# The combining exponential between the halves of the logits' copies, and a fold that waits for the next subtraction

**Trace summary.** One profiled execution on the slowest core, in us unless ns is written; L12 is line 12 of the kernel. 1 busy time (PEld: TensorE's weight loads), 2 busy tenths in 40 slices (PEclk: granted clock), 3 DMA queues, 4 the chain that ended last, 5 costly groups with the idle time before them and its releaser, 6 DMA issues. The chain is left out here.

```text
span 1567.7 us, 22309 instructions
## 1 busy us (share of the span) xinstructions
PE 1174.7 (75%) x8632; PEld 796.5 (51%) x8632; DVE 936.1 (60%) x1534; ACT 579.9 (37%) x1156; POOL 690.7 (44%) x607
## 2 busy tenths in 40 slices
PE   4145779967688688688888886788878768857865
PEld 3123648855465577444555553733333337635554
DVE  3775943324765111367999995359889949355222
ACT  3013122313377244322444444145566540225221
POOL 0026512332353366152656665139777828030163
PEclk8566999987889799899999998589899978968898
DMA  5901020011000455203000000001111228010242
GB/s 175 370 17 38 1 69 18 26 43 37 1 32 26 135 175 167 82 2 134 2 2 2 2 2 2 1 25 56 81 81 79 83 85 346 35 31 3 68 131 91
DMA packets 49580, 107.98 MB, mean 69 GB/s; under 512 B 6147, under 2 KB 35715, under 8 KB 44326
## 3 DMA queue, kind: packets, MB, share of 16 engines
q1 hardware_dynamic: 38838, 74.65, 13.5%
q0 software_dynamic: 10640, 31.93, 6.0%
HBM read 75.92 MB, written 40.32 MB: 74 GB/s over the span
## 5 line engine op out<-in xcount | busy, mean ns | idle before, releaser
L2147 ACT ACTIVATE work<-banks 128x384 f32<-128x384 f32 x256 | 104.9, 496 | 115.3 <-PE banks L2102 115.3
L493 POOL DMA_INDIRECT slots<-work,slot_of x80 | 78.2, 978 | 146.9 <-SPq L523 68.9
L2182 DVE TENSOR_REDUCE work<-banks 128x3 f32<-128x384 f32 x256 | 124.5, 550 | 23.1 <-PE banks L2079 22.2
L1471 PE MATMUL banks<-work 128*128 128x256 f32 x296 | 78.2, 411 | 39.6 <-DMA work<-in_l_rows,work 39.6
L2169 DVE SCALAR_TENSOR_TENSOR work<-work,const 128x512 f32<-128x512 f32 x128 | 96.1, 792 | 8.7 <-ACT work L2147 8.7
L2208 POOL TENSOR_TENSOR work<-big_b,const 128x256 f32<-128x256 f32 x64 | 51.0, 801 | 100.8 <-PE banks L2102 100.8
L1559 POOL DMA_INDIRECT choice_out<-work x74 | 71.7, 969 | 46.5 <-DVE work L1535 26.0
L2689 POOL TENSOR_TENSOR work<-work 128x2048 f32<-128x2048 f32 x16 | 72.7, 4546 | 25.6 <-DVE work L2655 25.6
L1471 PEld LDWEIGHTS banks<-work 128*128 128x128 f32 x296 | 57.1, 203 | 52.7 <-issue 29.9
L1276 DVE TENSOR_TENSOR work<-work,banks 128x384 f32<-128x384 f32 x64 | 31.2, 488 | 88.2 <-PE banks L1211 76.1
L1288 POOL DMA_INDIRECT choice_out<-work x40 | 38.4, 959 | 93.5 <-DVE work L1268 83.7
(11 more groups left out here) (436 smaller groups left out, 3130.6 us busy)
## 6 DMA issues: line engine op xcount, KB each, us to landing
combine<-big_b SPq DMA_DIRECT2D x16, 1024.0 KB, 3.8
big_a<-combine SPq DMA_DIRECT2D x12, 1024.0 KB, 7.1
work<-choice_out SPq DMA_DIRECT2D x20, 256.0 KB, 4.4
work<-slots SPq DMA_DIRECT2D x37, 130.0 KB, 3.4
big_a<-in_expert_w SPq DMA_DIRECT2D x1, 4096.0 KB, 14.8
big_b<-combine SPq DMA_DIRECT2D x4, 1024.0 KB, 6.0
slots<-in_empty SPq DMA_DIRECT2D x1, 2990.0 KB, 29.0
slots<-in_empty SPq DMA_DIRECT2D x1, 2600.0 KB, 10.6
```

Source lines behind the costliest of these rows:

```text
L493: return pool.indirect_dma_start(core.dram[f"slots{layer}"], bass.IndirectOffsetOnAxis(ap=core.slot_of[:, n:n + 1], axis=0), core.rows_sen ...
L1471: pe.matmul(pair(m)[:, h, :], lhsT=w1[:, m % RING, h, :], rhs=x_t[:, m % 2, :], start=True, stop=True).then_inc(in_ready, 1)
L2147: act.activation(pt[:, w % P_RING, g, :], ps[:, banks_of["turned", n], 0:W3], ACT.Exp).then_inc(exp_ready, 1)
L2182: dve.tensor_reduce(m[:, j, g, :], ps[:, banks_of["score", n], 0:W3].rearrange("p (a k) -> p a k", a=3), AX.X, ALU.max, negate=True).then_ ...
```

**Old kernel.**

| what | value |
|---|---|
| time, median of 3 (lowest to highest) | 1566.56 us (1563.55 to 1572.72) |
| the profiled execution's own time; its span | 1569.54 us; 1567.7 us |
| busy over the whole span: PE, DVE, ACT, POOL | 75%, 60%, 37%, 44% |
| VectorE in the stage, 16 of each: slot maxima L2651 | 58.0 us, 3624 ns each |
| subtraction L2655 | 38.5 us, 2405 ns each |
| expert maxima L2645 | 36.4 us, 2275 ns each |
| sum of experts L2664 | 36.4 us, 2272 ns each |
| sum of the fold L2675 | 31.5 us, 1971 ns each |
| reciprocals L2666 | 8.8 us, 553 ns each |
| GpSimd in the stage, 16 of each: shift L2689, multiplication L2695, fold L2700 | 4546, 3643, 2888 ns each |
| ScalarE in the stage: 64 copies of logits L2590, 16 dispatching exponentials L2594, 16 combining ones L2598, 64 copies of turned blocks L2606 | 597, 1924, 1903, 602 ns each |

**Computes.**

```python
logits = (jnp.einsum('tzd,ed->tze', x, phi_w) + phi_b).reshape(t, z, n, p)
D = jax.nn.softmax(logits, axis=3)
C = jax.nn.softmax(logits, axis=2)
X_tilde = jnp.einsum('tznp,tzd->npd', D, x)
...
Y = jnp.einsum('tznp,npH->tzH', C, Y_tilde)
```

**Modification.** ScalarE's copies of the next logits are split in two halves of two parts each, and the combining exponential of block n goes between them. GpSimd's fold of block n waits in addition for VectorE's subtraction of block n+1.

```diff
-            def store(m):
-                for c in range(NC):
+            def store(m, parts=range(NC)):
+                for c in parts:
                     n = m * NC + c + 1
                     act.wait_ge(logit_ready, n)
...
             for n in range(BLK):
                 if n + 2 < BLK:
-                    store(n + 2)
+                    store(n + 2, range(NC // 2))
+                exp_combine(n)
+                if n + 2 < BLK:
+                    store(n + 2, range(NC // 2, NC))
                 if n % TB == 0 and n > 0:
                     widen(n // TB - 1)
-                exp_combine(n)
                 store_turned(n)
...
                 pool.wait_ge(e2_ready, n + 1)
+                if n + 1 < BLK:
+                    pool.wait_ge(d1_ready, n + 2)
                 if n >= 1:
                     pool.wait_ge(s2_ready, n)
                 e = logit[:, n % RING]
```

**After the run.** New time over old: 0.9936, so faster.

The kernel takes 1559.38 us after the change (median of 13 runs, 1555.09 to 1567.20) against 1569.82 us before (median of 13 runs). The ratio is 0.9936 with a 95% interval of 0.9918 to 0.9954: about 10 us faster, between 7 and 13.

A forecast was written before the change was run, and what follows sets the result against it. VectorE was to set the pace of the stage from about 1029 to 1265 us once the exponential moved. The gain, 14.1 - 2.5 - 1 = 10.6 us, passed on whole, gave 1556 us, between 1549 and 1564.

The forecast's parts named there:

- The earlier start: Combining exponential, 1.90 us long, was to start after ScalarE's second copy of the next logits, about 2.7 us earlier.
- The 12.3 us: Cycle of TensorE's logits, ScalarE's copies and exponential was to fall from 14.95 to about 12.3 us, below VectorE's.
- VectorE's own need: VectorE's six operations in the stage from about 1029 to 1265 us were put at 13.1 to 13.3 us a block.
- The new wait: Fold waiting for VectorE's subtraction was to make VectorE wait 0.1 to 0.2 us a block, 2 to 3 in all.
- 20.2 us of idle time: VectorE's idle time before the fold's sum (14.1 us) and the next sum of experts (6.1 us); 14 us can go.
- The last block's idle: About 6 us of VectorE's idle time, where multiplication and fold have nothing beside them, was to stay.
- The 1 us for the start: A deduction of 1 us from the stage's gain, taken off for the start.
- The other side: GpSimd's and ScalarE's loop lengthens past VectorE's by 1 us a block, ending at 1576 us; chance of slower 0.05.

**Why the prediction was right in its time, and off in three of its terms.**

**Main cause.** The kernel became 10 us faster because the loop of TensorE and ScalarE no longer sets the pace of this stage. Before, ScalarE took the combining exponential only after four copies that came every 1.37 us as TensorE made the logits, and TensorE waited 2.5 us for that exponential before it could turn the block. At full clock that made 13.4 us a block against VectorE's 12.85, and 15 to 16.2 us where the clock was granted at 0.86 to 0.87 and the turning and adding took longer. With the exponential moved alone, the stage took 214.8 us instead of 227.0. With the fold's wait alone it took 227.7. With the old order but TensorE's four short bias matmuls left out, it took 215.1, though VectorE, GpSimd and ScalarE did the same work.

**Where the time was.** With the exponential moved alone, 8.6 of the 12.1 us that the stage got shorter lie in four blocks: 61.0 us before, with the clock granted at 0.86 to 0.87 and the turning at 2.50 to 3.68 us instead of 1.97, and 52.4 us with the exponential moved. (The kernel with the fold's wait alone had four such blocks too, of 15.0 to 15.2 us.) The lower clock still comes: with the whole change one turning took 3.47 us (at 1188.78 us), and the block around it took 13.13 us like the others. So in these executions most of the gain is that a slow TensorE no longer delays VectorE. Whether the shorter waits of TensorE also made slow stretches rarer isn't shown.

**The loop, and where it waits.** The prediction read the loop from one block, in which the exponential came 6.08 us after the first logits' matmul and the next block's logits 14.95 us after it, and that reading held. It said the exponential would start behind the second copy, 2.7 us earlier, and that the loop would take 12.3 us. The earlier start missed: ScalarE sits ready and waits another 2.04 us for GpSimd's subtraction, and the exponential starts 5.48 us after the first logits' matmul (1106.17 - 1100.69), 0.6 us sooner than before. The 12.3 us were never seen, as the loop now comes round with VectorE, every 13.1 us. The prediction itself put the end of that subtraction some 7 us after VectorE's, and it came 6.99 us after it (1106.14 against 1099.15), so it held the number that rules the earlier start out. The late start costs nothing, since GpSimd's subtraction follows VectorE's own pace: with the exponential moved alone, VectorE waited only in the last two blocks. VectorE's own need, put at 13.1 to 13.3 us a block by adding up its operations, was 12.85 us: most of them start some 0.1 us before the one ahead of them ends.

**The new wait was under-priced.** It was to cost 0.1 to 0.2 us a block, 2 to 3 us in all. With the wait a plain block takes 13.14 us and without it 12.87, 0.27 us a block, and the stages of the two kernels with the exponential moved differ by 4.0 us. The fold starts 0.14 us after the subtraction, runs 2.37 us, and another 0.02 us pass until the sum starts, 2.53 us in all from the subtraction's end; without the wait the sum starts 2.26 us after it. What the prediction left out is the handover of 0.14 us and that the next maxima start 0.08 us before the subtraction ends.

**Why the wait does not pay.** A fold that starts beside the subtraction takes 4.42 us instead of 2.37, so it looks slow, but it has made nearly all it lost good by the time that it is needed: it ended 2.23 us after the subtraction (1096.48 + 4.42 = 1100.90, against 1096.30 + 2.37 = 1098.67), as if it had stood still until then and begun at once. The subtraction kept its length. The Trainium skill, "SBUF — State Buffer", section "SBUF: two separate sides", says that VectorE with two inputs in SBUF and a GpSimd operation that reads SBUF take a shared pair of ports as an exclusive lock, and that the later one blocks fully. This trace agrees: 4.42 us is 2.19 us of the subtraction left plus 2.23 us. GpSimd's multiplication beside VectorE's reductions, which have one input, took 3.65 us, and 3.64 us in the last block with VectorE idle.

**The sum.** Of 20.2 us of idle time, 14.1 were to go and 2.5 to come back, less 1 for the start: 10.6 us, which from the 1566.56 us of three runs gave 1556. Measured in the stage: 8.1 us. Three terms were off. The last block's idle was sized right (6.06 and 6.07 us), but the block before it has no next logits and no next maxima either and keeps 2.3 us that the prediction counted as recoverable, so that moving the exponential alone brought 12.1 us and not 14.1. The wait cost 4.0 us rather than 2.5. The 1 us for the start does not show in the stage: 12.1 - 4.0 = 8.1. The kernel's own 10 us (7 to 13) agrees with both 8.1 and 10.6. So the total came out near the forecast with a stage that gave 2.5 us less, and that it came within 0.2 us of it (10.4 by the medians) is in part luck. No run shows that anything outside the stage, where nothing was changed, became faster.

**The other side.** The way in which it would have been slower, GpSimd's and ScalarE's loop passing VectorE's, did not come. ScalarE waits 15.5 us in all before its dispatching exponentials, nearly all of it for VectorE's subtraction, so ScalarE is ready ahead of it.

**What stays open.** Moving the exponential alone gave a ratio of 0.9897 (0.9863 to 0.9931) and the whole change 0.9936 (0.9918 to 0.9954). The intervals overlap, and the medians are 1558.70 and 1559.38 us, so for the whole kernel the price of the wait is not measured. It is shown only in the stage, by 0.27 us in block after block and 4.0 us between one profile of each. Why the clock fell where it did in the kernel before isn't shown either.

**What to carry to other kernels.**

When an engine that works in order serves two loops, look at what stands ahead of the operation that the slower loop needs. Here one exponential behind four copies made a loop of 13.4 us, 15 us where TensorE's clock was lower, beside an engine that needs 12.85, and the first blocks hid it, as a lead was used up; read the later blocks too. A loop with time to spare also takes up a slow stretch of one of its engines, and that was worth more here than the 0.5 us a block at full clock. An operation that is held up by a neighbour is not yet a cost: ask when its result is needed, before buying it freedom with a wait whose handover is paid in every block.

**What the runs showed of the hardware.**

- GpSimd's fold of 128 x 1024 numbers took 2.37 us apart from VectorE's subtraction and 4.42 us started 0.18 us after it, and then ended 2.23 us after the subtraction's end.
- VectorE's subtraction took 2.37 us beside that fold and 2.36 us in the kernel where the fold waits for it. In the first block, with GpSimd idle, it took 2.27 us; in the others the end of GpSimd's multiplication lies beside it for 0.2 to 0.3 us.
- With a semaphore from VectorE to GpSimd, 0.14 us passed from the end of one operation to the start of the other.
- Leaving out a matmul that reads only 3 rows of 128 shortened each part of the logits by 0.51 us (1.37 to 0.86), more than the 0.39 us for which it stood in the trace. The load side of TensorE stood idle for 0.76 us before each load of that matmul's weights, against 0.24 us between the loads in the kernel without it.
- The 16 turning matmuls of a block took 3.68 us at a granted clock of 0.50 (1092.66 us in the kernel before) and 1.97 us at 1.00 (1079.29 us). TensorE had waited 2.48 us ahead of the first and 2.49 us ahead of the second.
